# Edge sums with destinations as rows and messages in two parts, in a graph layer with experts

### What is the reference?

```python
xn = layernorm(x)
# edges: x_r = relu(segment_sum(...)) over destinations
all_msg = einsum('nf,rfo->rno', xn, weight)
msg = all_msg[rel_type, src] * norm
msg = msg * sigmoid(einsum('nf,rf->rn', xn, gate_weight)[rel_type, src])
agg = relu(segment_sum(msg, dst, n_nodes))
# linear attention; keys and values normalised within each head
q, k, v = split(xn @ w_qkv); k, v = inst_norm(k), inst_norm(v)
mix = (q @ (k.T @ v) / n) @ w_out + b_out
x = x + agg + mix
# experts, all eight computed, the weights of two are not zero
t = layernorm(x)
out = t
for e in range(8):
    h = gelu(t @ w1[e] + b1[e]); out = out + combine[:, e] * (h @ w2[e] + b2[e])
x = x + out
```

### Which lines change?

The destinations of a batch become the rows of the sum and the features its columns: the one-hot (ones and zeros, made for four chunks in one operation) is the matrix that stays in TensorE, and the messages stream through it in 256 columns. ScalarE multiplies the gathered messages by norm and copies a high part in fp32r, VectorE makes the low part, and TensorE sums both with the same one-hot. A pair of batches shares one PSUM bank and a fixed range of 128 destinations that starts at 64 i - 32, so that no offsets are read from registers; VectorE adds each pair in up to three pieces of rows. `agg` holds nodes as rows, `[128, 49, 256]`, and is also where x, the mix and the experts' results are summed and what is stored. The mix is computed by token, with the bias as a product of ones and `b_out`. The table has 49 full tiles. The general path, for edges that do not fit the ranges, is changed to match.

```diff
-SLOTS, HOTS = 4, 3
+SLOTS, HOTS = 4, 2
...
     def enough(g):
-        return BATCHES if START[g + 1] == TILES else -(-START[g + 1] * P * E // N // BATCH) + LAG
+        return min(BATCHES, 2 * (-(-(START[g + 1] * P + SHIFT) // PAIR)))
...
         if i == 0:
             batches_to(enough(g))
             order.append(("mix", g, 0))
-        elif i == 1:
-            order.append(("mix_back", g, 0))
-        elif i == 2:
+        elif i == 1 and SIZE[g] > 2:
             order.append(("mix", g, 1))
-        elif i == 3:
-            order.append(("mix_back", g, 1))
...
# SyncE, before the keys-and-values steps
-            wait_first_half(e)
-            load_kv(1)
+            e.wait_ge(s_messages, TILES * NB)
+            e.wait_ge(s_gates, TILES)
+            for i in range(3):
+                e.wait_ge(s_xnT_store[i], 32 * len(range(i, TILES, 3)))
+            load_kv(1)
+            wait_first_half(e)
...
# VectorE
-                for j in range(CHUNKS):
-                    m = e.tensor_scalar(onehot[:, b % HOTS, j, :], iota[:, :], offT[:, j, b:b + 1], nrmT[:, j, b:b + 1],
-                                        ALU.is_equal, ALU.mult)
-                m.then_inc(s_onehot, 1)
+                e.tensor_tensor(onehot[:, b % HOTS, :, :], iota[:, :].unsqueeze(1).to_broadcast([P, CHUNKS, P]),
+                                offT[:, :, b:b + 1].to_broadcast([P, CHUNKS, P]), ALU.is_equal).then_inc(s_onehot, 1)
+            def low_messages(b):
+                e.wait_ge(s_msg_high, b + 1)
+                e.tensor_tensor(msg_low[:, b % SLOTS, :, :], msg[:, b % SLOTS, :, :], raw(msg_high[:, b % 2, :, :]),
+                                ALU.subtract).then_inc(s_msg_low, 1)
...
-                cols = agg[:, :, bass.ds(base[b], WINDOW)]
-                e.tensor_tensor(cols, cols, bank[b % 2][:, 0:D].rearrange("p (h n) -> p h n", h=KH), ALU.add).then_inc(s_add_batch, 1)
+                t, row = divmod(i * PAIR - SHIFT, P)
+                spans = [((0, row), t + 1)] + ([((32, 64), t), ((64, P), t)] if row == 32 else [((row, P), t)])
+                spans = [(r, t_) for r, t_ in spans if 0 <= t_ < TILES]
+                for (r0, r1), t_ in spans:
+                    m = e.tensor_tensor(agg[r0:r1, t_, :], agg[r0:r1, t_, :], bank[i % 2][r0:r1, 0:D], ALU.add)
+                m.then_inc(s_add_pair, 1)
...
+            def add_mix(g, p):
+                k0, k1 = 2 * p, min(2 * p + 2, SIZE[g])
+                t0 = START[g]
+                rows_ = agg[:, t0 + k0:t0 + k1, :]
+                e.wait_ge(s_mix_sum, mix_use["mix", g, p] + 1)
+                e.wait_ge(s_add_pair, last_pair["mix", g, p])
+                e.scalar_tensor_tensor(rows_, rows_, 0.0, bank[3][:, 0:(k1 - k0) * D].rearrange("p (k o) -> p k o", o=D),
+                                       ALU.max, ALU.add).then_inc(s_misc, 1)
+                e.wait_ge(s_group_x, group_count(g))
+                e.wait_ge(s_misc, misc_use["mix", g, p] + 1)
+                e.tensor_tensor(rows_, rows_, x_in[:, k0:k1, :], ALU.add).then_inc(s_x_added, 1)
...
# VectorE at a batch
-                    if b + HOTS - 1 < BATCHES:
-                        one_hot(b + HOTS - 1)
-                    add_batch(b)
+                    if b + 1 < BATCHES:
+                        one_hot(b + 1)
+                        low_messages(b + 1)
+                    if b % 2:
+                        add_pair(b // 2)
...
# ScalarE; at batch b it does high_messages(b + 1), at the first also (0)
+            def high_messages(b):
+                e.wait_ge(s_gather[b % SLOTS], 16 * CHUNKS * (b // SLOTS + 1))
+                for j in range(CHUNKS):
+                    m = e.activation(msg[:, b % SLOTS, j, :], msg[:, b % SLOTS, j, :], ACT.Copy, scale=nrmT[:, j, b:b + 1])
+                m.then_inc(s_msg_scaled, 1)
+                if b >= 2:
+                    e.wait_ge(s_sum_batch, b - 1)
+                e.wait_ge(s_msg_scaled, b + 1)
+                e.copy(msg_high[:, b % 2, :, :], msg[:, b % SLOTS, :, :]).then_inc(s_msg_high, 1)
...
# TensorE
-                for h in range(KH):
-                    for j in range(CHUNKS):
-                        m = e.matmul(bank[b % 2][:, h * P:(h + 1) * P], msg[:, b % SLOTS, j, h * P:(h + 1) * P],
-                                     onehot[:, b % HOTS, j, :], start=j == 0, stop=j == CHUNKS - 1)
+                for j in range(CHUNKS):
+                    e.matmul(bank[i % 2][:, 0:D], onehot[:, b % HOTS, j, :], msg_high[:, b % 2, j, :],
+                             start=b % 2 == j == 0, stop=False)
+                    m = e.matmul(bank[i % 2][:, 0:D], onehot[:, b % HOTS, j, :], msg_low[:, b % SLOTS, j, :],
+                                 start=False, stop=b % 2 == 1 and j == CHUNKS - 1)
...
+            def mix(g, p):
...
+                for k in range(2 * p, min(2 * p + 2, SIZE[g])):
+                    o = bank[3][:, (k % 2) * D:(k % 2 + 1) * D]
+                    for i in range(2):
+                        e.matmul(o, one_p[0:1, :], bout_p[0:1, i, :], start=i == 0, stop=False)
+                    for q in range(KH):
+                        m = three(e, o, lambda i: xnT_g[:, i, q, k * P:(k + 1) * P], lambda i: mix_p[:, i, q, :],
+                                  False, q == KH - 1)
```

More of the change, by code:

```diff
@@ L83, in gps_layer @@
     assert D == 2 * P and D % P == 0 and BLOCK[0] <= P and E % BATCH and R * D % BANK == 0
+    assert BATCHES % 2 == 0 and PAIR == 64 and E * PAIR == 2 * BATCH * N
     NB = R * D // BANK
     PER = BANK // D
-    AGG = TILES * P + WINDOW
     PX = BANK // D
@@ L143, in gps_layer @@
             order.append(("dots", t - 1))
-        if t in (2, 3):
-            order.append(("zero_agg", t - 2))
-        if t == 4:
+        if t in (4, 5):
+            order.append(("zero_agg", t - 4))
+        if t == 6:
             order.append(("general",))
@@ L192, in gps_layer @@
         order.append(("store", g))
[L193 to L199, removed]
+    assert placed == BATCHES
+    misc_use, turn_use, mix_use, y_use = {}, {}, {}, {}
+    last_pair = {}
+    n_pair = 0
     for s in order:
-        if s[0] in ("mix", "mix_back", "turn_norm", "route", "turn_choice"):
+        if s[0] in ("mix", "turn_norm", "route", "turn_choice"):
             misc_use[s] = len(misc_use)
@@ L209, in gps_layer @@
         if s[0] == "batch":
-            n_batch = s[1] + 1
-            mixes_done[s[1]] = n_mix
+            n_pair = (s[1] + 1) // 2
         if s[0] == "mix":
[L213 to L218, removed]
+            mix_use[s] = len(mix_use)
+            last_pair[s] = n_pair
     turns_before = {}
@@ L237, in gps_layer @@
         bank = [ctx.enter_context(nc.psum_tensor(f"bank{i}", [P, BANK], F32)) for i in range(8)]
-        table = nc.dram_tensor("messages", [N, R * D], F32, kind="Internal").ap()
+        table = nc.dram_tensor("messages", [TILES * P, R * D], F32, kind="Internal").ap()
         xnT_dram = nc.dram_tensor("xnT_scratch", [GROUPS, P, 2, KH, GROUP * P], F32, kind="Internal").ap()
@@ L285, in gps_layer @@
         h_p = parts.carve(2, 2, KH, GROUP * P)
-        plain = Arena(sb("plain", [P, 23000], F32), 23000)
+        PLAIN = 22912
+        AGG = TILES * D
+        MSG = SLOTS * CHUNKS * D
+        HOT = 2 * CHUNKS * D + HOTS * CHUNKS * P
+        REST = PLAIN - AGG - MSG - HOT
+        with nc.sbuf_tensor("plain", [P, PLAIN], F32) as held:
+            plain = Arena(held, PLAIN)
+        agg = sb("agg", [P, TILES, D])
+        with nc.sbuf_tensor("msg", [P, SLOTS, CHUNKS, D], F32) as msg:
+            pass
+        msg_low = sb("msg_low", [P, SLOTS, CHUNKS, D], F32R)
+        msg_high = sb("msg_high", [P, 2, CHUNKS, D], F32R)
+        onehot = sb("onehot", [P, HOTS, CHUNKS, P], F32R)
+        rest = Arena(sb("rest", [P, REST]), REST)
+        onehot_g = msg[:, 1, :, 0:P]
         stage = plain.carve(2, R, D)
@@ L320, in gps_layer @@
[L320 to L324, removed]
+        ones1 = plain.carve(P)[0:1]
+        hs = rest.carve(6, 2 * INNER // HEAD)
+        rest_at = rest.at
+        sq = rest.carve(VK)
+        v_s = rest.carve(2, INNER)
+        k_s = rest.carve(2, INNER)
+        rest.at = rest_at
+        bd = rest.carve(PAIRS, P)
+        fold = rest.carve(PAIRS, D)
+        wout_s = rest.carve(PAIRS, D)
@@ L335, in gps_layer @@
[L335 to L340, removed]
+        rest.at = rest_at
+        x_in = rest.carve(GROUP, D)
+        x3 = rest.carve(2, D)
+        g_s = rest.carve(KH, GROUP * P)
+        stB = rest.carve(GROUP, 8)
+        mvB = rest.carve(GROUP, 2)
+        sdB = rest.carve(4, GROUP)
+        lgB = rest.carve(3, GROUP, X)
@@ L359, in gps_layer @@
         s_experts_in, s_group_xnT = sem("experts_in"), sem("group_xnT")
-        s_group_x = [sem(f"group_x{i}") for i in range(2)]
-        s_out_store = [sem(f"out_store{i}") for i in range(2)]
+        s_group_x, s_out_store = sem("group_x"), sem("out_store")
         s_gather = [sem(f"gather{i}") for i in range(SLOTS)]
@@ L460, in load_group @@
```

(78 more changed lines are left out.)

188 lines of the change are left out of this document (73 added, 115 removed).

### What does the profiler show before the change?

The page is one execution under the profiler, slowest core; times in us unless marked ns, Lnnn a source line. Parts: engine busy times, 40 slices in busy tenths (PEclk is TensorE's granted clock), DMA queues, the critical chain, the costliest instruction groups (busy, mean ns, idle before and its releaser), DMA issues.

```text
span 1927.2 us, 30567 instructions
## 1 busy us (share of the span) xinstructions
PE 1798.5 (93%) x11137; PEld 1608.6 (83%) x11137; DVE 1175.9 (61%) x3496; ACT 772.4 (40%) x1428; POOL 778.5 (40%) x812
## 2 busy tenths in 40 slices
PE   5999999999998599999699999999999999999988
PEld 4877888888887499998698988989898888889988
DVE  6554555444443476667566767667676675767754
ACT  4555665555553333332133323334233341432443
POOL 2000000000000366767775666666566665557600
PEclk8999999999999799999899999999999999999999
DMA  7665777655553574444443342433324333333400
GB/s 217 229 232 205 280 286 291 243 208 219 221 221 124 214 272 140 143 146 132 127 124 102 102 123 86 132 102 105 121 85 127 105 107 103 93 113 112 111 17 16
DMA packets 113877, 295.68 MB, mean 153 GB/s; under 512 B 18106, under 2 KB 73778, under 8 KB 104406
## 3 DMA queue, kind: packets, MB, share of 16 engines
q1 hardware_dynamic: 75200, 189.27, 26.7%
q0 software_dynamic: 38528, 104.46, 18.8%
HBM read 162.70 MB, written 130.96 MB: 152 GB/s over the span
## 4 chain that ended last, share of the span: by engine, by line
PE 84%; DVE 7%; DMA 3%; issue 2%; POOL 2%; SPq 1%; ACT 1%; DVEq 0%; ACTq 0%
PE bank L51 21%; PE bank L53 21%; PE bank L52 21%; PE bank L1333 15%; PE bank L1322 2%; POOL plain L581 2%; DMA messages<-plain 2%; DVE plain L947 1%; PE bank L1398 1%; PE bank L1226 1%; SPq L479 1%; DVE plain L980 1%; PE bank L1438 1%; DMA plain<-messages,idxT 1%; PE bank L1201 1%
## 5 line engine op out<-in xcount | busy, mean ns | idle before, releaser
L581 POOL DMA_INDIRECT plain<-messages,idxT x784 | 767.7, 979 | 1046.6 <-issue 868.6
L51 PE MATMUL bank<-parts 128*128 128x512 f32 (+2 forms) x2232 | 815.4, 365 | 74.5 <-DVE plain L980 34.7
L53 PE MATMUL bank<-parts 128*128 128x512 f32 (+2 forms) x2232 | 788.4, 353 | 0.0
L52 PE MATMUL bank<-parts 128*128 128x512 f32 (+2 forms) x2232 | 787.8, 353 | 0.0
L51 PEld LDWEIGHTS bank<-parts 128*128 128x128 f32 x2232 | 428.3, 192 | 129.0 <-issue 58.6
L53 PEld LDWEIGHTS bank<-parts 128*128 128x128 f32 x2232 | 427.2, 191 | 55.1
L52 PEld LDWEIGHTS bank<-parts 128*128 128x128 f32 x2232 | 428.6, 192 | 46.2
L1333 PE MATMUL bank<-plain 128*128 128x128 f32 x3136 | 391.6, 280 | 21.6 <-DMA plain<-messages,idxT 18.0
L1333 PEld LDWEIGHTS bank<-plain 128*128 128x128 f32 x3136 | 376.9, 196 | 28.3 <-DMA plain<-messages,idxT 20.5
L1152 ACT ACTIVATE plain<-bank,small 128x512 f32<-128x512 f32 (+1 forms) x208 | 135.0, 662 | 386.2 <-PE bank L53 367.8
L654 DVE TENSOR_SCALAR plain<-bank,plain 128x256 f32<-128x256 f32 x392 | 171.1, 479 | 163.1 <-PE bank L53 109.5
(11 more groups left out here) (150 smaller groups left out, 943.4 us busy)
## 6 DMA issues: line engine op xcount, KB each, us to landing
messages<-plain SPq DMA_DIRECT2D x48, 2048.0 KB, 6.8
parts<-xnT_scratch SPq DMA_DIRECT2D x20, 1024.0 KB, 5.2
xnT_scratch<-parts SPq DMA_DIRECT2D x98, 128.0 KB, 3.3
plain<-messages,idxT POOLq DMA_INDIRECT x784, 2.8
w_parts<-parts SPq DMA_DIRECT2D x32, 256.0 KB, 2.4
parts<-w_parts SPq DMA_DIRECT2D x4, 2048.0 KB, 20.1
plain<-in_x SPq DMA_DIRECT2D x48, 128.0 KB, 7.1
plain<-in_x SPq DMA_DIRECT2D x10, 512.0 KB, 4.5
```

The costliest lines, as they stand in the source:

```text
L51: e.matmul(out, left(0), right(0), start=start, stop=False)
L52: e.matmul(out, left(0), right(1), start=False, stop=False)
L53: return e.matmul(out, left(1), right(0), start=False, stop=stop)
L581: e.indirect_dma_start(msg[:, b % SLOTS, j, :], None, table_rows, bass.IndirectOffsetOnAxis(idxT[:, j, b:b + 1], 0)).then_inc(s_gather[b % ...
```

### What were the times without the change?

| | |
|---|---|
| median of 3 | 1929.08 us |
| profiled execution, its time | 1929.21 us |
| profiled execution, its span | 1927.2 us |
| TensorE busy | 1798.5 us (93%) |
| VectorE busy | 1175.9 us (61%) |
| ScalarE busy | 772.4 us (40%) |
| GpSimd busy | 778.5 us (40%) |
| line 1333, the edge sums' products | 391.6 us busy, 3136 records |
| line 581, the gathers | 767.7 us busy, 784 of them; in the timeline 1.25 us apart at their closest |
| one keys-and-values step in the timeline | 5.4 us (750.06 - 744.63) |

### What happened to the run time?

Change in run time: +7.0%.

The changed kernel takes 2064.2 us, the median of 8 runs (2060.0 to 2072.14), beside 1929.72 us for the kernel before (8 runs). The ratio is 1.0701, with a 95% interval from 1.0683 to 1.0719. The profiled execution has a span of 2057.3 us at a mean granted clock of 0.932 (before: 1927.2 us at 0.977).

The account below looks back on a forecast made before the run. The prediction took TensorE to bound the kernel where the change acts. It summed 1929 + 35 (keys-and-values steps) - 80 (expert groups) to about 1884 us and predicted 1880 us, 8 times in 10 between 1815 and 1945.

Parts of the forecast that it names:

- The sizes of the new work: Per batch: TensorE's products 0.96 us, about 1.0 us less; VectorE about 1.0 us more; ScalarE some 2.6 us new.
- four engines near 66 us make a group of 73 us: Eleven expert groups with batches: TensorE 67, VectorE 66, ScalarE 60, gathers 62 us; group 80 to 73, about 80 gained.
- The allowance of 6 to 7 us for waiting: Expert groups: engines so near each other wait for each other, so 73 us a group with TensorE at about 67.
- TensorE's own term: Edge sums: about 1.0 us less TensorE for each of 196 batches, 195 us; about 67 us in an expert group.
- The keys-and-values steps with batches: Squares, reduction, root and messages in order: about 6.2 us a step instead of 5.4, 35 us lost over some 42 steps.
- The strongest way to the other side: Expert groups: ScalarE's message work, waiting for gathers, delays GELUs and expert products; groups stay 80 us, kernel about 1960; slower 0.16.

### Why was the prediction wrong?

The forecast was 1880 us, between 1815 and 1945, with a chance of 0.8 that the kernel is faster. It takes 2064.2 us.

**The main cause.** The edge sums' new number format needs the messages in two parts, and these are made by ScalarE (scaling and high copy, 2.75 us a batch) and then VectorE (low part, 1.23 us a batch), each in the order of its other work, only one batch ahead of the products. TensorE waits for the low part for 169.7 us, and its mean clock falls from 0.977 to 0.932. With the edge sums alone put back to plain float32, norm in the one-hot, and everything else of the change kept, the kernel takes 1918.9 us: the whole loss is gone, 145 us.

**The sizes of the new work were right.** The forecast had 0.96 us of products a batch at full clock, about 1.0 us more for VectorE and 2.6 us more for ScalarE. The trace has the products 0.12 us apart at full clock, VectorE at 475.8 us for its three message lines against 303.5 us for the two before (0.9 us more a batch), and ScalarE at 538.5 us for 196 batches (2.75 us). In the expert groups VectorE was put at 66 us a group and ScalarE at 60; in the ten groups of four tiles they are busy for 66.4 and 59.1 us each.

**The step that failed: four engines near 66 us make a group of 73 us.** The forecast let a group fall from 80 to 73 us. The groups of four tiles took 79.9 us before, as the forecast had read them, and take 87.9 us after; the eleventh group, of three tiles, went from 65.8 to 84.5 us. In place of a gain of about 80 us the groups lost 99. The allowance of 6 to 7 us for waiting was a guess, not taken from the order of the work. The waiting has a structure: ScalarE's activations wait for TensorE's expert products (263.9 us in all), and behind them it scales and copies; VectorE waits for ScalarE's copy (163.9 us); TensorE waits for VectorE's low part (169.7 us). When ScalarE's part is made two batches ahead, with the same work on all engines, the kernel takes 1995.2 us, the groups of four tiles take 83.6 us, and VectorE's wait for the copy is 21.2 us: about half of the loss is this wait.

The rest is not a matter of one place in the order. Moving a batch from behind the routing to ahead of it gains nothing (2067.5 us); TensorE's wait for the low part falls from 64.2 to 41.7 us between 1000 and 1800 us, and its wait for VectorE's expert sums rises from 33.1 to 51.4 us. VectorE is then late for the one or the other, and what was seen to help is less work: without the low part the kernel takes 1921.8 us, without the scaling 1963.9 us. The Trainium skill ("TensorE: Matmul & The Clock Gate", Architectural detail) calls the queues of ScalarE and VectorE strictly first in, first out; in the trace the low part stood behind the routing chain although its input had been ready since 1496.8 us, and started at 1499.4 us, which agrees.

**TensorE's own term failed too, with the clock left out of the sum.** The forecast had TensorE at about 67 us a group, by counting 1.0 us less a batch at an unchanged clock. It was busy for 76.1 us of a group of four tiles before (761.42 us in ten) and for 73.8 us after (737.52 us in ten), 2.4 us less instead of 12 or 13, while the granted clock of these groups went from 0.99 to 0.92. One of the missing microseconds belongs to the rest of the change: with the edge sums in plain float32 and that rest kept, TensorE is busy for 77.1 us of a group. That the clock goes with TensorE's gaps was seen from two sides. Without the low part its products are the same and its gaps fewer, and the mean clock is 0.954 instead of 0.932. With all edge products made twice, 188 us more of work, the mean clock rises to 0.97 and the kernel takes 2091.6 us, only 27 us more. So once the message work was there, most of what the change took from TensorE had little worth.

**The keys-and-values steps with batches came out nearly as forecast.** The forecast followed the order of the work here: squares, reduction, root and messages, 6.2 us a step instead of 5.4, and 35 us lost. Measured are 6.34 us instead of 5.43 over 40 steps, 36 us lost. The chain is not quite the one written down: ScalarE's squares of the next step (746.42 us) run beside VectorE's low part (746.54 us), and it is the low part, 1.23 us, that stands between the copy and the next reduction (747.68 us). The two are of nearly one size (1.08 and 1.23 us), so that the sum came out in part by luck. With the edge sums in plain float32 these steps take 214.1 us instead of 253.6.

**Two terms were missing from the sum.** The first eight of the keys-and-values steps became 19 us shorter, because TensorE no longer waits 22.0 us for a load there; this shows also with the edge sums in plain float32, but the order of the loads was not changed alone. And between the last of these steps and the first expert group 10 us were lost; TensorE waits for the low part for 30.4 us there.

**The strongest way to the other side** had been put as ScalarE's message work holding back the experts' activations and so the expert products, with groups of 80 us and 1960 us. The kernel did become slower, but not in this way: TensorE's expert products waited for the activations and their second parts for 3 us in all, and ScalarE for gathers for 21.5 us. The expert products waited for VectorE's expert sums (47.2 us, before 34.7), and the edge products for the low part. It was also priced as if the worst that could happen were no gain in the groups.

What stays open: how the half that the earlier high part leaves divides between VectorE's amount of work, a lead that is still too short and the clock that falls with TensorE's gaps. In that run ScalarE's copy waits 108.9 us for one of its two buffers to come free, and the gathers have 10% of the chain that ended last instead of 2%; a third buffer was not run.

### What carries over to other kernels?

When work moves from the bounding engine to engines that feed it, don't add up busy times and take the largest: write down one step of each engine's order and follow who waits for whom, with the number of batches of lead between producer and consumer. In this kernel that method gave 6.2 us for a step that took 6.34, and the comparison of busy times gave 73 us for a group that took 87.9. A second in-order hop (ScalarE, then VectorE, then TensorE) wants a lead for each hop. And a saving on TensorE counts only if TensorE stays busy; if it opens gaps, the clock falls with them, and making the work twice is a cheap test of whether it is on the path.

### What did the runs show of the hardware?

The gathers' instructions on GpSimd became longer: 979 ns a gather before, 1082 ns after, with single ones of 1.8 us beside the low part. The timeline of the kernel after:

```profile
1513.96 1.23 DVE L801 TENSOR_TENSOR msg_low<-msg,msg_high 128x1024 fp32r<-128x1024 f32 x1 [5.20 <-ACT msg_high L1135]
1514.20 1.80 POOL L587 DMA_INDIRECT msg<-messages,idxT  x1 [0.30 <-issue]
```

With the low part left out the mean is 1013 ns, and with the edge sums in plain float32 989 ns; without the scaling, where the low part stays, it is 1108 ns. So most of the lengthening goes with VectorE's low part, which reads two large operands: between 1000 and 1200 us of the kernel after, the 40 gathers that overlap a low part take 1.33 us in the mean and the 74 others 1.00 us (a long one is also likelier to overlap). The Trainium skill ("SBUF — State Buffer", SBUF: two separate sides) says that of a VectorE operation with two inputs in SBUF and a GpSimd operation that reads SBUF the one that starts first gets a shared pair of ports for its whole length, and the other is blocked. The longer gathers beside the low part fit this; that a gather's instruction reads SBUF in this way is shown by no run. ScalarE waited only 21.5 us for gathers in all, and they have 2% of the chain that ended last, so this mattered little here.

In plain float32 the same number of streamed columns took nearly the same time whichever side streams: sixteen records of 128 columns (messages held, one-hot streamed) took 1.95 us before, eight of 256 columns (one-hot held, messages streamed) 1.89 us with float32 restored.
